# Fetching some gathered rows as columns of a transposed table with VectorE, in a two-layer graph kernel

## The edit

From round 2 to round 23, the last gather of some more tiles is left out: two tiles of a round in the first layer (11 and 15), three in the second (5, 11 and 15). In the first 25 tiles after a layer's first one, the node table is read again, turned by TensorE and copied by VectorE into partitions 64 to 127 of the accumulators, as 64 features by 12,500 nodes. VectorE then loads the node numbers of the 128 edges into registers and copies one column of 64 x 1 per edge, 20 in a tile (first layer) or 28 (second), into a block of 64 x 128, which it copies over the transposed rows in PSUM just before they are used. The four row-fetched tiles move from 3, 7, 11, 15 to 3, 7, 9, 13, ScalarE's share of their rows is dealt out over other tiles, and two rounds instead of one stand unrolled before the loop. The core of the diff:

```diff
-X_AT = (3, 7, 11, 15)
+X_AT = (3, 7, 9, 13)
+COL_AT = (5, 11, 15)
+COL_FROM = 2
...
+    COLS0, COLS1 = COL_AT[len(COL_AT) - 2:], COL_AT[len(COL_AT) - 3:]
+    COLS_A_STEP = {1: 12, 2: 20, 3: 28}
...
+        node_sb = sb("node_sb", [P, 2 * NC * D])
+        agg_sb, first_sb = node_sb[:, 0:NC * D], node_sb[:, NC * D:2 * NC * D]
+        columns = node_sb[D:P, 0:N]
...
-                for c in range(HT - 1 if by_rows(i, m) else HT):
+                for c in range(HT - 1 if by_rows(i, m) or by_columns(i, m, cols) else HT):
...
+            def load_stage(t, table, turned, landed):          # ScalarE
...
+                act.dma_start(col_stage.rearrange("p (j w) -> p j w", j=GB)[:, :, D:2 * D], rows).then_inc(landed, 16)
...
+            def turn(t, k, used, landed, done):                # TensorE
...
+                for j in range(GB):
+                    last = pe.transpose(bank[3 - k][:, j * NP:(j + 1) * NP], col_stage[:, j * 2 * D:(j + 1) * 2 * D], ident[0:NP, 0:NP])
...
+            def keep_columns(t, k, turned, out):
...
+                V.tensor_copy(columns[:, g * GB * NP:(g + 1) * GB * NP].rearrange("f (p j) -> f j p", j=GB),
+                              bank[3 - k][D:P, 0:GB * NP].rearrange("f (j p) -> f j p", j=GB)).then_inc(out, 1)
+
+            def fetch_columns(i, m, cols, out, idx_landed, done):
...
+                _, vals = nc.values_load_multi_w_load_instructions(
+                    col_idx[0:1, at:at + n], engines=[mybir.EngineType.DVE],
+                    min_val=0, max_val=N - 1, skip_runtime_bounds_check_because="an edge's source is a node")
+                for r in range(n):
+                    p = (first + r) % P
+                    ins = V.tensor_copy(col_sb[cols[(first + r) // P]][:, p:p + 1], columns[:, bass.ds(vals[r], 1)])
...
+            def place_columns(i, m, k, cols, done, placed):
...
+                    V.tensor_copy(bank[2 + k][D:P, (J - 1) * P:J * P], col_sb[m]).then_inc(placed, 1)
...
             def layer0(t, u, k, i, m, last=False):
...
+                place_columns(i, m, k, COLS0, col_done, col_placed)
                 V.tensor_tensor(msg_sb...
...
                 one_hot(hot_lo, lo_sb, t, n, NC)
+                keep_columns(t, k, turned, turned_out)
+                fetch_columns(i, m, COLS0, turned_out, col_idx_in, col_done)
...
+                place_columns(i, m, k, COLS1, col1_done, col1_placed)
                 V.tensor_tensor(pre_sb...
                 copy_idx(t + 2, k, idx1_ready)
+                fetch_columns(i, m, COLS1, turned1_out, col1_idx_in, col1_done)
                 if not last:
                     hold(t + 1, 1 - k)
```

More of the change, by code:

```diff
@@ L36, in build @@
 def build(nc, x, src_streams, dst, attr_streams, W1n, b1n, W2n, b2n, W1e, b1e, W2e, b2e,
-          res_w, dp_scale, gamma, beta, W1, b1, W2, b2, hw_src, out):
+          res_w, dp_scale, gamma, beta, W1, b1, W2, b2, hw_src, hw_cols, out):
     N, D = x.shape
@@ L56, in build @@
     ACT_SHARES = [(3, 0, P), (2, 96, P)]
-    ACT_STEPS = {0: (0, 0, 12), 1: (0, 12, 8), 2: (0, 20, 12), 3: (0, 32, 8), 4: (0, 40, 12), 5: (0, 52, 8), 6: (0, 60, 12),
-                 7: (0, 72, 8), 8: (0, 80, 8), 9: (0, 88, 12), 10: (0, 100, 8), 11: (0, 108, 12), 12: (0, 120, 8),
+    ACT_STEPS = {0: (0, 0, 12), 1: (0, 12, 12), 2: (0, 24, 8), 3: (0, 32, 12), 4: (0, 44, 12), 5: (0, 56, 8), 6: (0, 64, 12),
+                 7: (0, 76, 12), 8: (0, 88, 8), 9: (0, 96, 12), 10: (0, 108, 12), 11: (0, 120, 8),
                  13: (1, 0, 8), 14: (1, 8, 12), 15: (1, 20, 12)}
+    COLS0, COLS1 = COL_AT[len(COL_AT) - 2:], COL_AT[len(COL_AT) - 3:]
+    COLS_A_STEP = {1: 12, 2: 20, 3: 28}
     ACT_INDEX_AT = {13: 0, 0: 1}
@@ L98, in build @@
         h_sb = sb("h_sb", [NP, NC * D])
-        agg_sb = sb("agg_sb", [P, NC * D])
-        first_sb = sb("first_sb", [P, NC * D])
+        node_sb = sb("node_sb", [P, 2 * NC * D])
+        agg_sb, first_sb = node_sb[:, 0:NC * D], node_sb[:, NC * D:2 * NC * D]
+        columns = node_sb[D:P, 0:N]
         sq_sb = sb("sq_sb", [P, CH * D])
@@ L156, in build @@
         got_sb = [sb(f"got_sb{i}", [P, J * 2 * D]) for i in range(2)]
-        last_block = [agg_sb[:, b * 2 * D:(b + 1) * 2 * D] for b in range(NB)]
+        col_stage = sq_sb[0:NP, NB * 2 * D:(NB + J) * 2 * D]
+        col_sb = {m: sq_sb[D:P, (NB + J - 1 + n) * P:(NB + J + n) * P] for n, m in enumerate(COL_AT)}
+        col_idx = sq_sb[0:1, (NB + J - 1) * P:(NB + J - 1 + len(COL_AT)) * P].bitcast(I32)
+        last_block = [sq_sb[:, b * 2 * D:(b + 1) * 2 * D] for b in range(NB)]
         offsets_sb = sb("offsets_sb", [FULL * NB, P], I32)
@@ L192, in build @@
         offsets_in, offsets_scaled, offsets_stored = sem("offsets_in"), sem("offsets_scaled"), sem("offsets_stored")
+        stage_in, turned, turned_out, col_idx_in, col_done, col_placed = [sem(s) for s in ("stage_in", "turned", "turned_out", "col_idx_in", "col_done", "col_placed")]
+        stage1_in, turned1, turned1_out, col1_idx_in, col1_done, col1_placed = [sem(s) for s in ("stage1_in", "turned1", "turned1_out", "col1_idx_in", "col1_done", "col1_placed")]
         hid_lin, slope_ready = sem("hid_lin"), sem("slope_ready")
@@ L220, in supertiles @@
         def supertiles(eng, body):
-            for m in range(U):
-                body(m, m // 2, m % 2, 0, m)
-            with eng.Fori(1, FULL - 1) as i:
+            for t in range(COL_FROM * U):
+                body(t, t // 2, t % 2, t // U, t % U)
+            with eng.Fori(COL_FROM, FULL - 1) as i:
                 for m in range(U):
@@ L235, in gathered_into, with by_columns, gather_count @@
             return last_block[X_AT.index(m)][:, (c - HT + 2) * D:(c - HT + 3) * D] if m in X_AT and c >= HT - 2 else got_sb[k][:, c * D:(c + 1) * D]
-        def gather_count(u, k, i, m):
+        def by_columns(i, m, cols):
+            return m in cols and (not isinstance(i, int) or COL_FROM <= i < FULL)
+        def gather_count(u, k, i, m, cols):
             full = u * (HT * 16) + HT * 16
@@ L242, in gather_count, with turn_group @@
             if isinstance(i, int) and i == FULL:
-                return full - (FULL - 1) * (NB * 16)
-            return i * (U // 2 * HT * 16 - NB * 16) + (m // 2 + 1) * (HT * 16) + NB * 16 - sum(x <= m for x in X_AT) * 16
+                return full - (FULL - 1) * (NB * 16) - (FULL - COL_FROM) * (len(cols) * 16)
+            rows_here = NB * 16 - sum(x <= m for x in X_AT) * 16
+            if isinstance(i, int) and i < COL_FROM:
+                return i * (U // 2 * HT * 16 - NB * 16) + (m // 2 + 1) * (HT * 16) + rows_here
+            cols_here = COL_FROM * (len(cols) * 16) - sum(x <= m for x in cols) * 16
+            return i * (U // 2 * HT * 16 - NB * 16 - len(cols) * 16) + (m // 2 + 1) * (HT * 16) + rows_here + cols_here
+        def turn_group(t):
+            return t - 1 if isinstance(t, int) and 1 <= t <= NG else None
         def blocks(t, c0, n=CH):
@@ L426, in _, with gather @@
             pool.wait_ge(table_stored, 32 * NCH)
-            def gather(table, ready, used, landed, t, k, i, m):
+            def gather(table, ready, used, landed, cols, t, k, i, m):
                 pool.wait_ge(ready, t + 1)
@@ L438, in gather @@
                     ).then_inc(landed[k], 16)
-            supertiles(pool, lambda t, u, k, i, m, last=False: gather(node_table, idx_ready, xT_done, got_in, t, k, i, m))
+            supertiles(pool, lambda t, u, k, i, m, last=False: gather(node_table, idx_ready, xT_done, got_in, COLS0, t, k, i, m))
             pool.wait_ge(plan_step, LAST_IDX_STEP)
@@ L458, in _ @@
             pool.wait_ge(table1_stored, 32 * NCH)
-            supertiles(pool, lambda t, u, k, i, m, last=False: gather(node_table1, idx1_ready, bT_done, got1_in, t, k, i, m))
+            supertiles(pool, lambda t, u, k, i, m, last=False: gather(node_table1, idx1_ready, bT_done, got1_in, COLS1, t, k, i, m))
             pool.wait_ge(stored1[0], 16 * (ST // 2 + 1))
@@ L555, in fetch_rows @@
                     act.dma_start(act_idx[n][:, :], row_offsets[bass.ds((i + 1) * NB + b, 1), p0:p1]).then_inc(idx_landed[n], 16)
+                if m not in ACT_STEPS:
+                    return
                 n, first, rows = ACT_STEPS[m]
@@ L572, in fetch_rows, with load_col_idx @@
                     act.dma_start(last_block[b][p:p + 1, D:2 * D].bitcast(U8), table_bytes[:, bass.ds(vals[r], ROW_BYTES)]).then_inc(landed[b][p * 2 // P], 16)
+            def load_stage(t, table, turned, landed):
+                g = turn_group(t + 1)
+                if g is None:
+                    return
+                if g:
+                    act.wait_ge(turned, g)
+                rows = table[g * GB * NP:(g + 1) * GB * NP, :].rearrange("(p j) d -> p j d", p=NP)
+                act.dma_start(col_stage.rearrange("p (j w) -> p j w", j=GB)[:, :, D:2 * D], rows).then_inc(landed, 16)
+            def load_col_idx(i, m, cols, done, landed):
```

(74 more changed lines are left out.)

## The program it belongs to

```python
# layer 0
x_t  = mlp(h)                       # per node
msgs = x_t[src] * e_t * dp_scale    # one gathered row of 64 floats per edge
agg  = segment_sum(msgs, dst)
# layer 1
edge_features = concatenate([x[dst], x[src] - x[dst]])
messages = relu(edge_features @ W1 + b1) @ W2 + b2
out = segment_max(messages, dst)
```

## The kernel as it stood

| what | before |
|---|---|
| time, median of 3 runs | 8132.88 us (8132.56 to 8133.83) |
| the profiled execution: time, span | 8137.36 us, 8135.2 us |
| busy: GpSimd, TensorE matmul, VectorE, ScalarE | 6044.1, 4869.8, 3491.3, 1769.4 us |
| share of the chain that ended last: GpSimd, issue, DMA, TensorE, VectorE | 46%, 21%, 16%, 11%, 4% |
| gathers into the main buffers: count, mean, idle before them put down to issue | 5868, 945 ns, 1648.8 us |

### One profiled run, no edit

One profiled execution on the slowest core, in us unless ns is written; L12 is line 12 of the kernel. 1 busy time (PEld: TensorE's weight loads), 2 busy tenths in 40 slices (PEclk: granted clock), 3 DMA queues, 4 the chain that ended last, 5 costly groups with the idle time before them and its releaser, 6 DMA issues.

```text
span 8135.2 us, 119732 instructions
## 1 busy us (share of the span) xinstructions
PE 4869.8 (60%) x15268; PEld 2561.4 (31%) x15268; DVE 3491.3 (43%) x4600; ACT 1769.4 (22%) x2883; POOL 6044.1 (74%) x6388
## 2 busy tenths in 40 slices
PE   6666666666666666666335555555555555555551
PEld 4333333333333333333213223333323333333330
DVE  5555555555555555555623333333333333333333
ACT  2222112211222122222112222222222222222220
POOL 3777777777777777777777777777777777777776
PEclk9666666666666666666555555555555555555555
DMA  3333333333333333333113333333333333333332
GB/s 109 95 94 100 95 94 100 94 94 101 89 94 96 98 95 95 100 94 84 44 55 80 83 82 83 82 82 82 84 82 82 82 83 82 82 82 83 82 82 51
DMA packets 513730, 701.88 MB, mean 86 GB/s; under 512 B 180930, under 2 KB 182952, under 8 KB 512748
## 3 DMA queue, kind: packets, MB, share of 16 engines
q0 software_dynamic: 203904, 209.21, 14.5%
q10 hardware_dynamic: 218802, 362.53, 13.2%
q1 hardware_dynamic: 90298, 123.99, 4.5%
HBM read 373.89 MB, written 321.22 MB: 85 GB/s over the span
## 4 chain that ended last, share of the span: by engine, by line
POOL 46%; issue 21%; DMA 16%; PE 11%; DVE 4%; ACTq 2%; ACT 1%; POOLq 0%; DVEq 0%; SPq 0%
POOL got_sb L435 43%; DMA got_sb<-node_table,idx_sb 10%; PE psum L751 9%; DMA agg_sb<-node_table,idx_sb 5%; DVE msg_sb L1038 2%; POOL agg_sb L463 1%; ACTq L572 1%; POOL first_rows L456 1%; POOL agg_sb L435 1%; PE psum L729 0%; DMA seg_sb<-seg_rows 0%; DVE idx_sb L1009 0%; ACTq L567 0%; PE psum L718 0%; PE psum L778 0%
## 5 line engine op out<-in xcount | busy, mean ns | idle before, releaser
L435 POOL DMA_INDIRECT got_sb<-node_table,idx_sb x5868 | 5545.2, 945 | 1900.3 <-issue 1648.8
L751 PE MATMUL psum<-ident,got_sb 128*128 128x128 f32 x2934 | 822.2, 432 | 2441.7 <-DMA got_sb<-node_table,idx_sb 1904.1
L751 PEld LDWEIGHTS psum<-ident,got_sb 128*128 128x128 f32 x2934 | 514.7, 215 | 3108.9 <-DMA got_sb<-node_table,idx_sb 2273.5
L1154 DVE TENSOR_TENSOR_SCAN held_sb<-psum,held_sb,eT_sb 128x512 f32<-128x512 f32 x390 | 500.1, 1282 | 1371.9 <-ACT eT_sb L667 1371.9
L534 ACT ACTIVATE rows_sb<-psum 128x512 f32<-128x512 f32 x782 | 459.9, 588 | 2334.7 <-PE psum L751 1890.0
L1038 DVE TENSOR_TENSOR msg_sb<-eT_sb,psum 128x512 f32<-128x512 f32 x391 | 268.9, 688 | 1492.0 <-PE psum L751 1489.0
L751 PE MATMUL psum<-ident,run_sb 128*128 128x128 f32 x3128 | 827.8, 420 | 3.4 <-DVE run_sb L1173 2.1
L887 PE MATMUL psum<-act_sb,W_sb 128*128 128x512 f32 x782 | 752.4, 1066 | 4.2 <-ACT act_sb L673 3.6
L1161 DVE TENSOR_TENSOR hid_sb<-held_sb,psum 128x512 f32<-128x512 f32 x391 | 268.9, 688 | 1124.4 <-PE psum L751 1124.4
L784 PE MATMUL psum<-hid_sb,W2e_sb 128*128 128x512 f32 x782 | 723.0, 1028 | 12.9 <-DVE hid_sb L1025 12.9
L673 ACT ACTIVATE act_sb<-hid_sb 128x512 f32<-128x512 f32 x391 | 246.1, 629 | 2049.5 <-DVE hid_sb L1161 1875.6
(11 more groups left out here) (147 smaller groups left out, 3917.4 us busy)
## 6 DMA issues: line engine op xcount, KB each, us to landing
agg_sb<-node_table SPq DMA_DIRECT2D x16192, 0.2 KB
scan_rows<-rows_sb ACTq DMA_DIRECT2D x782, 256.0 KB
agg_sb<-node_table ACTq DMA_DIRECT2D x7360, 0.2 KB
held_in<-first_rows ACTq DMA_DIRECT2D x391, 256.0 KB
first_rows<-zeros SPq DMA_DIRECT2D x96, 1024.0 KB
got_sb<-node_table,idx_sb POOLq DMA_INDIRECT x5868
attr_sb<-in_attr_streams ACTq DMA_DIRECT2D x391, 128.0 KB
seg_sb<-seg_rows ACTq DMA_DIRECT2D x782, 2.0 KB
```

Source lines behind the costliest of these rows:

```text
L435: pool.indirect_dma_start(gathered_into(k, m, c), None, table, bass.IndirectOffsetOnAxis(ap=idx_sb[k][:, s * J + j:s * J + j + 1].bitcast( ...
L751: last = pe.transpose(bank[b][:, j * P:(j + 1) * P], rows(j), ident[:, :])
L1154: V.tensor_tensor_scan(held_sb[k][:, :], bank[0][:, :], aT_sb[:, :], start, ALU.mult, ALU.add).then_inc(held_done, 1)
```

## On the chip

| what | before | after |
|---|---|---|
| time, median | 8133.35 us (8132.56 to 8135.07, 4 runs) | 7995.50 us (7995.24 to 7996.03, 4 runs) |
| span of the profiled execution | 8135.2 us | 7993.5 us |
| GpSimd busy, instructions | 6044.1 us, 6388 | 5937.7 us, 6278 |
| VectorE busy, instructions | 3491.3 us, 4600 | 5232.0 us, 18840 |

What follows compares the result with a forecast made beforehand. GpSimd's gathers were taken to bound both layers. From 8132.9 us, 137.6 us for 110 gathers came off and 10 us for tiles in which VectorE comes last went on: 8005 us, range 7985 to 8110.

Steps and rivals of the forecast that it cites:

- GpSimd bounds both layers and every slot taken from it comes off the end: Both layers: all other engines wait for GpSimd's gathers; leaving out 44 x 1.248 + 66 x 1.253 saves 137.6 us.
- the column work fits into VectorE's idle time: VectorE, per tile: 20 columns cost 3.3 to 4.7 us against 4.75 idle (layer 0), 28 cost 4.6 to 6.5 against 6.37.
- The allowance of 10 us for tiles in which VectorE comes last: Both layers: some 10 us of the saving is lost in tiles where VectorE finishes last.
- The strongest way to slower: VectorE: register loads make a column 0.27 us, rounds 154 and 158 us, time about 8200 us; slower by over 0.2%: 0.19.
- the prediction's sum: VectorE's round in layer 1: 16 tiles x 3.4 us of other work + 384 columns x 0.27 us = 158 us.
- The 5.3 us of other work in a tile of layer 0: VectorE, layer 0: estimated some 5.3 us busy a tile without columns, used in 16 x 5.3 + 256 x 0.27 = 154 us.

## Afterwards

### Why the prediction was right

The main cause: GpSimd's gathers set the pace of both layers, one in 1.248 us, and 110 of them are gone. 110 x 1.248 = 137.3 us, and the kernel became 137.9 us shorter (8133.35 to 7995.50). It is shown from both sides. With all of the new work in place and the 110 gathers issued as well, the kernel took 8132.2 us, as before the change; with the gathers left out and the column copies left out too, it took 7996.3 us, as after it. The gathers carry the gain, and VectorE's 14080 copies carry neither gain nor loss.

Point by point:

- That GpSimd bounds both layers and every slot taken from it comes off the end: right. The prediction had 137.6 us, from 1.248 us in layer 0 and 1.253 us in layer 1. The second was a little high, since its window ended after the layer; inside the layer the pace is 1.248 us before and after.
- That the column work fits into VectorE's idle time: right. 20 columns were put at 3.3 to 4.7 us and 28 at 4.6 to 6.5 us, from the 166 ns of a copy of indices and 67 ns of a register operation. They took 2.04 us in a tile of layer 0 and 3.55 us, after a gap of 1.18 us for the load of the registers, in one of layer 1. The sum had no term for that gap; that it fits all the same is luck, since a column took 126 ns there and not the 166 to 233 of the sum. VectorE then still waited for the next transposes, 2.73 us in the tile of layer 0, and 0.62 and 1.32 us in two tiles of layer 1.
- The allowance of 10 us for tiles in which VectorE comes last: this term was wrong in size. It was nothing. Taking all the copies out moved the time from 7995.5 to 7996.3 us, and tripling them to 7993.1 us (one run). Without the allowance the sum would have been 7995.3 us.
- The strongest way to slower: with a column of 0.27 us, the loading of the registers included, VectorE would become the bound and the time about 8200 us. This did not happen, since the 28 columns of a tile of layer 1 take 1.18 + 3.55 us, 0.17 us a column. The danger is real and was priced too low. With the whole column work done twice, VectorE spends 9.8 us on the columns of such a tile (7006.19 to 7015.96 us), 0.35 us a column, and the kernel took 9514.7 us (one run). By the prediction's sum 0.35 us gives 16 x 3.4 + 384 x 0.35 = 189 us for a round of layer 1; it took 199.5 us (121 slots of 1.248 us, and 48.5 us more). The rest comes from spreading VectorE's work evenly over the 16 tiles of a round: a tile with 28 columns grew to 12.9 us or more against GpSimd's 9.4 us, and the two tiles without columns, at 7.5 and 9.9 us, won little back. What 0.27 us would cost, no run shows. The 5.3 us of other work in a tile of layer 0 was also a little high: the busy time of its window, 1893.2 of 3700 us, gives some 5.0 us for a tile of 9.7 us.

What a column costs has two parts. In layer 1 of the changed kernel the copies start 126 ns apart. With two copies from each register value a column takes 156 ns, and with three 186 ns, the copies then 62 ns apart; the time does not move. In layer 0 of the changed kernel, where VectorE's sequencer had register values ready, copies with a new value each start 60 ns apart. So VectorE takes 60 to 62 ns from one copy of 64 x 1 to the next, and the 126 ns are the pace of its sequencer. The records show 57 ns of them as a register operation, and a further copy from the same value adds 30 ns; what makes up the remainder isn't seen. The Trainium skill, "VectorE: DVE Perf Modes", section "The TRN2 errata — SBUF-src ops pay a fixed extra latency per instruction", gives 58 cycles plus the elements for a copy from SBUF to SBUF, and some 150 cycles measured as the fixed term of a single one; at its 0.96 GHz an estimate from it is 61 ns and 156 ns. The trace agrees with both, the first as the distance of copies in a row (62 ns), the second as the duration recorded for one (150 ns); that the first is a distance is how it comes out here, and the page does not say it.

A rival that the prediction had not named is that VectorE's copies hold up GpSimd. They don't here: in 3200 us of layer 1 GpSimd started 2563 gathers before the change, 2563 with one copy for each column and 2563 with three, and a gather's median stayed at 944 ns. The Trainium skill, "SBUF — State Buffer", section "SBUF: two separate sides", warns that a copy of fp32 within SBUF on VectorE can shut GpSimd out while it prepares a DMA. No run here shows that for copies of 64 x 1.

### What to carry to other kernels

When one engine issues at a fixed pace and everything waits for it, count its slots: moving a slot to another engine is worth its pitch (here 137.9 us for 110 slots of 1.248 us), as long as the other engine's work in each tile, in its order, stays under the pace. Read the room from the idle time in the tile that carries the work, not from an average over the loop, because tiles without that work may give little back. For many small instructions with addresses from registers, look at their distance in the trace and not at their recorded duration, and let one register value serve as much work as it can: the first copy from a value took 126 ns here, a further one 30 ns.

### What was not expected of the hardware

- Two more copies from each register, 28160 in all, cost nothing on the path: 7993.1 us against 7995.5 us. They brought a column from 126 to 186 ns, which VectorE's idle time still took up. A recorded duration of 150 to 270 ns went with a distance of 62 ns.
- Loading 20 node numbers from SBUF into VectorE's registers takes 1.35 us, and loading 28 takes 1.85 us (medians of the loads in layer 0 and in layer 1; 1.1 to 5.0 us in all 594). Of that some 1.2 us stand open in a tile of layer 1, and none in the tile of layer 0 shown, where the load lies ahead of the copies while VectorE is still at work.
- 1741 us of added busy time on VectorE left the end of the program where the gathers put it. Some 1070 us more, with three copies of each column (5232.0 to 6301.8 us), did so too; the same columns fetched twice, registers and all, at 6950.1 us busy, lengthened it by 1519 us. By the busy share alone, 79% and 73% of the span, the first of these two would seem the closer to being the bound.
